# Two-layer block on one core: entry filter spread on ScalarE, first tiles normalised between the x1 additions, chunk states sorted one tile later

## What was changed

- The chunk states are sorted and transposed after row tile 16 instead of 15 (`STATES_AT`); the squares of the outputs on ScalarE follow it by one tile.
- GpSimd's eight spreads of the entry filter become eight activations on ScalarE, two per round in rounds 3 to 6 of the loop of projections. Their source moves from tC to the end of tF, and the exponentials become two activations instead of one.
- VectorE normalises the first three tiles between the x1 additions 4 to 7, where before it did so after all eight. The banks of the output projection are taken in the order 4, 5, 6, 7, 0, 2, 1, 3, and the first projection waits for six x1 additions instead of eight.
- The square roots for the middle tiles move into round 2 of the loop on ScalarE.

```diff
--- before.py
+++ after.py
@@ -32,6 +32,7 @@
 PART_ORDER = [3, 0, 1, 2]
 X1_ORDER = [NS - 1, 0, 1, NS - 2] + list(range(2, NS - 2))
 FIRST = 3
+X1_BANKS = [4, 5, 6, 7, 0, 2, 1, 3]
 GATED_AT = 6
 LO, HI = 0, 1
 HALF = H * J * HD // 2
@@ -45,7 +46,7 @@
 WB = 6
 EARLY_EXPERTS = 3
 IN_ROWS = N // ET
-STATES_AT = 15
+STATES_AT = 16
 CG, CH = 4, 8
 NG, NH = P // CG, P // CH
 GROUPS = [(0, 2), (2, 6)]
@@ -213,7 +214,7 @@
             return col.rearrange("p (h k) -> p h k", k=HD).unsqueeze(2).broadcast_to([P, H // 2, J, HD])
 
         znT, x1_acc, v_acc = tDE[:, 0:N], tDE[:, N:2 * N], tK
-        arg_h, arg_f = tC[:, 0:T * NP1], tC[:, 512:512 + NH * T]
+        arg_h, arg_f = tC[:, 0:T * NP1], tF[:, N - NH * T:N]
         toep = tC[:, 1024:1024 + NG * T]
         exp_e, carry, hpad = tC[:, 2048:2560], tC[:, 2560:2560 + NH], tC[:, 2576:2640]
         loc, enter, leave = tB, tJ, tF[:, 0:NG * CG * NP1]
@@ -665,22 +666,25 @@
                 xi = tA[:, i * SC:(i + 1) * SC]
                 dve.wait_ge(s("wo0_done"), n + 1)
                 dve.wait_ge(s("x_biased"), n + 1)
-                v.tensor_tensor(xi, ps[(4 + n) % 8][:], xi, ALU.add).then_inc(s("x1_ready"), 1)
+                v.tensor_tensor(xi, ps[X1_BANKS[n]][:], xi, ALU.add).then_inc(s("x1_ready"), 1)
                 dve.wait_ge(s("x1_ready"), n + 1)
                 last = token_stats(i, tA)
                 if n == 3:
                     link(last)
                     mean_var(first_tiles)
-                elif n == 5:
+                elif n == 4:
                     dve.wait_ge(s("std_ready"), 4)
                     invert_std(first_tiles)
                     second_var(first_tiles)
+                    normalise(TURN_ORDER[0], tA, tG).then_inc(s("xn_ready"), 1)
+                elif n == 5:
+                    dve.wait_ge(s("std_ready"), 5)
+                    second_std(first_tiles)
+                    normalise(TURN_ORDER[1], tA, tG).then_inc(s("xn_ready"), 1)
+                elif n == 6:
+                    normalise(TURN_ORDER[2], tA, tG).then_inc(s("xn_ready"), 1)
             link(last)
             mean_var(middle_tiles)
-            dve.wait_ge(s("std_ready"), 5)
-            second_std(first_tiles)
-            for m in range(FIRST):
-                normalise(TURN_ORDER[m], tA, tG).then_inc(s("xn_ready"), 1)
             dve.wait_ge(s("std_ready"), 6)
             invert_std(middle_tiles)
             second_var(middle_tiles)
@@ -764,6 +768,7 @@
             link(v.scalar_tensor_tensor(out=prob, in0=one, scalar=-4.0, in1=prob, op0=ALU.mult, op1=ALU.add))
 
             dve.wait_ge(s("filters_ready"), 1)
+            dve.wait_ge(s("enter_ready"), 2)
             for m in range(4):
                 dve.wait_ge(s("chunk_done"), m + 1)
                 n = SC if m < 3 else SC - 1
@@ -1027,17 +1032,19 @@
                     gate_out(j - 2)
                 if j >= STATES_AT + 3:
                     square_o(j - STATES_AT - 3)
+            square_o(4)
             roots(0)
-            square_o(5)
             bias_out(NT - 1)
             gate_out(NT - 2)
+            square_o(5)
             gate_out(NT - 1)
             square_o(6)
             square_o(7)
             roots(1)
 
             act.wait_ge(s("args_ready"), 1)
-            a.activation(tC[:, 0:1024], tC[:, 0:1024], ACT.Exp).then_inc(s("exps_ready"), 1)
+            a.activation(arg_h, arg_h, ACT.Exp)
+            a.activation(arg_f, arg_f, ACT.Exp).then_inc(s("exps_ready"), 1)
             link(a.activation(carry, M["polesF"], ACT.Exp, scale=float(T)))
             link(a.activation(exp_e, M["polesE"], ACT.Exp, scale=M["ago"]))
             for n in range(NH):
@@ -1058,8 +1065,16 @@
                 if n == CG - 1:
                     last.then_inc(s("filters_ready"), 1)
 
+            def spread_enter(n):
+                if n == 0:
+                    act.wait_ge(s("enter_ready"), 1)
+                    act.wait_ge(s("o_meaned"), NS)
+                last = a.activation(enter[:].rearrange("p (g a t) -> p g a t", g=NH, a=CH)[:, :, n, :],
+                                    arg_f.rearrange("p (g t) -> p g t", g=NH), ACT.Copy, scale=M["mask8"][:, n:n + 1])
+                if n == CH - 1:
+                    last.then_inc(s("enter_ready"), 1)
+
             spread_taps(0)
-            root(some_tiles(rstd, False), some_tiles(var, False), eps5, (s("var_ready"), 6), s("std_ready"))
             act.wait_ge(s("wo0_done"), NS)
 
             def start_taps(comp, m, to, banks):
@@ -1074,8 +1089,6 @@
                              ps[6].rearrange("p (t n) -> p t n", t=ST), ACT.Copy).then_inc(s("xv_ready"), 1)
 
             for n in range(NS + 2):
-                if n == 2:
-                    root(some_tiles(rstd2, False), some_tiles(var, False), eps6, (s("var_ready"), 7), s("std_ready"))
                 if 1 <= n <= NS:
                     i = TURN_ORDER[n - 1]
                     act.wait_ge(s("zn_turned"), n)
@@ -1084,16 +1097,21 @@
                 if n >= 2:
                     start_taps(2, n - 2, v_acc, [ps[0], ps[1]])
                     start_taps(1, n - 2, x1_acc, [ps[2], ps[3]])
+                if n == 2:
+                    root(some_tiles(rstd, False), some_tiles(var, False), eps5, (s("var_ready"), 6), s("std_ready"))
                 if n < NS:
                     i = TURN_ORDER[n]
                     act.wait_ge(s("xn_turned"), NS + n + 1)
-                    if n == 2:
-                        act.wait_ge(s("enter_ready"), 1)
-                    elif n == FIRST:
+                    if n == FIRST:
                         act.wait_ge(s("filters_ready"), 1)
                     a.activation(tC[:, i * SC:(i + 1) * SC], ps[4][:], ACT.Copy).then_inc(s("xnT_ready"), 1)
+                if n == 2:
+                    root(some_tiles(rstd2, False), some_tiles(var, False), eps6, (s("var_ready"), 7), s("std_ready"))
                 if n < CG - 1:
                     spread_taps(n + 1)
+                elif n < CG - 1 + 4:
+                    spread_enter(2 * (n - CG + 1))
+                    spread_enter(2 * (n - CG + 1) + 1)
                 if n >= GATED_AT:
                     take_xv(n - GATED_AT)
             for i in range(NS + 2 - GATED_AT, NS):
@@ -1471,7 +1489,7 @@
             pe.wait_ge(s("y0_gated"), 2 * NT)
             for n, i in enumerate(X1_ORDER):
                 for t in range(i * ST, (i + 1) * ST):
-                    o = ps[(4 + n) % 8][:, (t % ST) * P:(t % ST + 1) * P]
+                    o = ps[X1_BANKS[n]][:, (t % ST) * P:(t % ST + 1) * P]
                     last = t_.matmul(o, lhsT=tG[:, t * P:(t + 1) * P], rhs=F["woT"], start=True, stop=True)
                 last.then_inc(s("wo0_done"), 1)
 
@@ -1505,7 +1523,8 @@
                 if n >= 2:
                     if n == 2:
                         pe.wait_ge(late_in, 16)
-                        pe.wait_ge(s("x1_ready"), NS)
+                    if n in (2, FIRST):
+                        pe.wait_ge(s("x1_ready"), 6 if n == 2 else NS)
                     pe.wait_ge(s("znT_ready"), n - 1)
                     project1(2, n - 2, [ps[0], ps[1]])
                     project1(1, n - 2, [ps[2], ps[3]])
@@ -1561,7 +1580,7 @@
                 project1(0, m, [ps[0], ps[1], ps[4][:]])
             for k in range(NS):
                 if k == 0:
-                    pe.wait_ge(s("enter_ready"), 1)
+                    pe.wait_ge(s("enter_ready"), 2)
                     pe.wait_ge(s("seen_ready"), 1)
                     pe.wait_ge(s("xvT_ready"), NS)
                 elif k >= 2:
@@ -1844,6 +1863,7 @@
                 g.tensor_tensor(xi, xi, tB[:, i * SC:(i + 1) * SC], ALU.add).then_inc(s("x_biased"), 1)
 
             pool.wait_ge(s("ssm_in"), 16)
+            pool.wait_ge(s("inter_done"), NS + 2)
             h3, f3 = arg_h.rearrange("p (t n) -> p t n", n=NP1), arg_f.rearrange("p (g t) -> p g t", g=NH)
             g.tensor_tensor(h3, V["poles"].unsqueeze(1).broadcast_to([P, T, NP1]),
                             M["ramp"][:, 0:T].unsqueeze(2).broadcast_to([P, T, NP1]), ALU.mult)
@@ -1857,12 +1877,7 @@
                 link(g.tensor_tensor(h3[:, :, 0:n], h3[:, :, 0:n], h3[:, :, n:2 * n], ALU.add))
             link(g.tensor_tensor(hpad[:, T - 1:2 * T - 1], h3[:, :, 0], h3[:, :, 1], ALU.add))
             g.tensor_tensor(hpad[:, T - 1:T], hpad[:, T - 1:T], V["skip"], ALU.add).then_inc(s("taps_ready"), 1)
-            link(g.tensor_tensor(f3, f3, M["resF"].unsqueeze(2).broadcast_to([P, NH, T]), ALU.mult))
-            pool.wait_ge(s("o_meaned"), NS)
-            for n in range(CH):
-                last = g.tensor_tensor(enter[:].rearrange("p (g a t) -> p g a t", g=NH, a=CH)[:, :, n, :], f3,
-                                       M["mask8"][:, n:n + 1].unsqueeze(2).broadcast_to([P, NH, T]), ALU.mult)
-            last.then_inc(s("enter_ready"), 1)
+            g.tensor_tensor(f3, f3, M["resF"].unsqueeze(2).broadcast_to([P, NH, T]), ALU.mult).then_inc(s("enter_ready"), 1)
 
```

## The computation

```python
xn = layernorm(x)                                  # eps 1e-5
x  = x + delta_rule_attention(xn) + top1_ffn(xn)   # 4096 tokens, D = 128, 8 experts of 512
...
# delta_rule: S += beta * k (v - k S)^T ; o = q S ; o = rmsnorm(o) ; o @ Wo.T + bo
# top1_ffn:   y = relu(xn @ W1[e] + b1[e]) @ W2[e] + b2[e] ; y * gate

xn = layernorm(x)                                  # this is "x1" below
z  = rmsnorm(xn) @ in_proj.T                       # three components: x2, x1, v
z  = causal_conv3(z) + short_b
h  = sum_n residues[:, n] * exp(log_poles[:, n] * t)
xv = x1 * v
y  = (causal_conv(xv, h) + xv * D_skip) * x2       # long convolution over 1024 steps
y  = y @ out_proj.T + xn ; y = y + gated_mlp(rmsnorm(y))
x  = x + y + top2_ffn(xn)
```

## The kernel as it stood

| | |
|---|---|
| time, median of 3 | 807.05 us |
| profiled execution | 810.51 us, span 808.7 us |
| granted TensorE clock, mean | 0.942 of full |
| busy PE / DVE / ACT / POOL | 722.4 / 515.6 / 381.6 / 413.6 us |
| chain that ended last, by engine | PE 59%, DVE 26%, issue 5%, DMA 4%, POOL 3%, ACT 2% |

### Profiler output for the unedited kernel

How to read it: one execution, slowest core, us unless ns; L and a number is a source line. 1 busy time by engine, 2 the same in 40 slices (tenths; PEclk the granted TensorE clock), 3 DMA queues, 4 the chain that set the end, 5 groups by cost and what they waited for, 6 DMA issues and landing times.

```text
span 808.7 us, 9620 instructions
## 1 busy us (share of the span) xinstructions
PE 722.4 (89%) x3328; PEld 473.2 (59%) x3328; DVE 515.6 (64%) x819; ACT 381.6 (47%) x665; POOL 413.6 (51%) x362
## 2 busy tenths in 40 slices
PE   2999999999999777899699987486999999998997
PEld 1645555545555334788599845354885556555665
DVE  7478999999999999099433547997775100011342
ACT  1553644545455423578355325366546464554321
POOL 1027699888999999455222229333036433555000
PEclk9999999999999999999799657598899999999999
DMA  8000002004001005953610041000000000000011
GB/s 334 1 0 1 1 1 105 0 1 173 15 17 65 20 14 135 229 177 112 202 69 2 1 161 28 0 1 1 1 1 2 0 1 1 0 1 1 27 39 40
DMA packets 25679, 40.00 MB, mean 49 GB/s; under 512 B 10840, under 2 KB 18904, under 8 KB 25184
## 3 DMA queue, kind: packets, MB, share of 16 engines
q1 hardware_dynamic: 23136, 35.16, 13.7%
q0 software_dynamic: 2496, 4.24, 1.6%
HBM read 31.45 MB, written 11.91 MB: 54 GB/s over the span
## 4 chain that ended last, share of the span: by engine, by line
PE 59%; DVE 26%; issue 5%; DMA 4%; POOL 3%; ACT 2%; SPq 1%; DVEq 0%; POOLq 0%
PE state L1289 7%; PE ps L1220 6%; PE ps L1421 4%; DVE ps L535 4%; DVE tK L542 4%; PE state L1636 3%; PE state L1623 3%; PE state L1629 3%; PE ps L1645 3%; DVE tK L528 3%; PE state L1685 3%; PE ps L1676 3%; PE ps L1305 2%; DVE pred L595 2%; PE state L1380 2%
## 5 line engine op out<-in xcount | busy, mean ns | idle before, releaser
L1806 POOL TENSOR_TENSOR tI<-tJ,tDE 128x512 f32<-128x512 f32 x124 | 156.3, 1295 | 37.0 <-ACT tJ L936 36.6
L1289 PE MATMUL state<-tK,fx 128*128 128x512 f32 x256 | 127.7, 621 | 18.1 <-DVE tK L542 17.3
L936 ACT ACTIVATE tJ<-state 128x1024 f32<-128x1024 f32 x64 | 65.3, 1022 | 103.2 <-DVE tK L528 99.8
L1220 PE MATMUL ps<-tC,wt 128*128 128x512 f32 x192 | 93.0, 603 | 1.5 <-DVE tC L428 0.9
L1289 PEld LDWEIGHTS state<-tK,fx 128*128 128x128 f32 x256 | 45.6, 192 | 79.9 <-DVE tK L542 41.1
L535 DVE TENSOR_REDUCE ps<-tK 128x128 f32<-128x1024 f32 x64 | 78.3, 1224 | 1.1
L528 DVE TENSOR_TENSOR tK<-state,tFG 128x1024 f32<-128x1024 f32 x62 | 75.2, 1213 | 5.7 <-PE state L1289 4.9
L542 DVE TENSOR_TENSOR tK<-tFG,ps 128x1024 f32<-128x1024 f32 x64 | 77.7, 1214 | 1.1
L1305 PEld LDWEIGHTS ps<-fx,tI 128*128 128x128 f32 x512 | 57.3, 141 | 22.0 <-issue 21.7
L1897 POOL TENSOR_TENSOR tK<-tJ 128x512 f32<-128x512 f32 x28 | 34.6, 1266 | 62.0 <-PE ps L1645 54.4
L1305 PE MATMUL ps<-fx,tI 128*128 128x128 f32 x512 | 61.3, 273 | 3.8 <-ACT tFG L941 2.0
(11 more groups left out here) (277 smaller groups left out, 1470.4 us busy)
## 6 DMA issues: line engine op xcount, KB each, us to landing
tBH<-experts SPq DMA_DIRECT2D x12, 514.5 KB, 5.3
tDE<-experts SPq DMA_DIRECT2D x11, 514.5 KB, 3.7
xs<-blank SPq DMA_DIRECT2D x1, 2990.0 KB, 16.0
tBH<-xs SPq DMA_DIRECT2D x1, 2080.0 KB, 9.5
tA<-x SPq DMA_DIRECT2D x4, 512.0 KB, 6.7
tA<-x SPq DMA_DIRECT2D x1, 2048.0 KB, 7.8
tJ<-maps SPq DMA_DIRECT2D x2, 1024.0 KB, 11.1
tBH<-y SPq DMA_DIRECT2D x1, 2048.0 KB, 7.9
```

Source lines behind the costliest of these rows:

```text
L936: a.activation(copies[t % 2][:, hf * HALF:(hf + 1) * HALF], state[:, hf * HALF:(hf + 1) * HALF], ACT.Copy).then_inc(s(f"state_copied{hf}"), 1)
L1220: last = t_.matmul(ps[5 + n if g < 2 else 5][:], lhsT=fold0[:, tap * 3 * P + n * P:tap * 3 * P + (n + 1) * P], rhs=tC[:, g * SC + tap * P: ...
L1289: last = t_.matmul(state[:, c:c + SC], lhsT=F["nident"], rhs=outer[:, c:c + SC], start=False, stop=True, skip_group_check=True)
L1806: last = g.tensor_tensor(out, half(copies[t % 2], hf)[:, :, n * HD:(n + 1) * HD, :], q.unsqueeze(2).broadcast_to([P, H // 2, HD, HD]), ALU ...
```

## On the chip

Change in run time: -0.99%.

The kernel takes 798.17 us (median of 4 runs, 797.66 to 799.41) where the kernel before takes 806.49 us beside it (4 runs, 805.12 to 807.17): a ratio of 0.9901 with a 95% interval of 0.9883 to 0.9920, or about 8.3 us less.

A forecast was written before the change was run, and what follows sets the result against it. TensorE was taken to bound the end of the expert feed-forward, VectorE the layer norm: 807 - 4 - 4.2 - 0.5 + 1 = 799.3 us, perhaps 1 us less for a warmer TensorE, so 798.5 us, range 794.5 to 803.

The forecast's parts named there:

- the early normalisation: Layer norm behind the x1 additions: normalising three tiles earlier starts TensorE's transposes sooner and hides their latency, gaining 0.5 us.
- the tile: End of the first layer's expert feed-forward: one row tile moves into TensorE's wait before the state transposes, gaining about 4 us.
- the spread on ScalarE: Eight spreads of about 0.64 us, two per round; in the last round, where VectorE already waits, about 1 us lost.
- the last term: TensorE after the shortened wait before the state transposes: slightly warmer, which may bring 1 us more.
- The data of the states: Return from DRAM before the eight transposes: the moved tile's expert fetch precedes the state stores, but arrival should not move.
- VectorE's small mean-and-variance operations: Layer norm behind the x1 additions: without GpSimd's spread beside them, five slow operations and one of 0.52 us give back 4.2 us.
- the y rows return earlier: After the expert feed-forward: y rows leave earlier, taking GpSimd's additions and filter arguments off the path; no separate size given.

The follow-up runs named there:

- the states alone: The kernel before with the states sorted one tile later and ScalarE's squares and last gates in the new order; spread, normalisation and banks as before: 795.9 us, ratio 0.9879.

## Looking back

### Why the prediction was right, and where steps of it were not

The forecast was 798.5 us and the time is 798.17 us; the direction and the size hold. The sum behind it holds in its total and not in every term, and that the total is met within 0.4 us is in part luck: the early normalisation was taken 1.4 us too high in it, while the tile gave 0.5 us more and the spread on ScalarE cost 0.3 us less than forecast, and the last term, 1 us for a higher clock, is not shown (it makes the sum 798.3, which was given as 798.5). With the terms as measured and without that one the sum is 807 - 4.5 - 4.25 + 0.9 + 0.66 = 799.8 us, 1.6 us above the measured time.

**Main cause.** Sorting the chunk states one row tile later does two things. It puts a tile of expert work into TensorE's wait for the states (6.19 us before, 1.98 after). And it lets the y rows (the expert outputs that GpSimd adds in) be fetched about 10 us earlier, so that GpSimd is done with its filter work before VectorE takes the mean and variance. This one part, with the new order of squares and gates that goes with it, brought the kernel to 795.9 us where the kernel before took 807.1 beside it: by the medians more than the whole change. The rest of the change, without it, gave 801.8 us. How much of this is the tile and how much the order of gates was not tried. The two gains overlap, as both end the same collision between GpSimd and VectorE.

**The moved tile was to be worth about 4 us: right.** The data of the states was expected to arrive no later for it, and VectorE's copy of it starts at 395.86 us where it started at 395.54. From the copy of the states to the first x1 addition the change needs 91.8 us; two kernels with the states at the old place needed 96.3 and 96.4. That is 4.5 us. The profiled execution of the kernel before shows 100.2 there, because TensorE was at the lower granted clock some microseconds of work longer, and whoever takes the difference of the two traces reads 8.4 us.

**Without GpSimd's spread beside them, VectorE's small mean-and-variance operations were to give back 4.2 us: right in mechanism and size, wrong in what brings it.** In the kernel before, GpSimd multiplied eight blocks in 8.02 us from 499.46 us on, and five of VectorE's seven operations took 0.95 to 0.97 us each. With seven of the eight left out they took 0.17 to 0.19 us (all seven 1.24 us instead of 5.49, which is 4.25 less), the stretch from the first x1 addition to the first taps fell from 29.4 to 24.9 us, and the kernel to 800.8 us. The prediction took the move to ScalarE as the cure. It is not needed: with the states alone the spread still takes 8.02 us on GpSimd, ends 0.2 us before the first of the small operations, and they take 0.17 to 0.19 us. With the change kept and the spread put back on GpSimd the kernel took 797.1 us, no more than the change's 798.2. The prediction saw that the y rows return earlier, but did not follow this to the spread, the last link of the same chain on GpSimd.

The Trainium skill, "SBUF — State Buffer", section "Who interferes with whom", says that a VectorE instruction with two SBUF inputs, or in a mode that uses both ports, and a GpSimd instruction that reads SBUF exclude each other for a whole instruction, and that a VectorE instruction with one SBUF input outside these modes is not touched. The traces agree. Three of the five slow operations have two inputs in SBUF. The other two have one, and the trace does not show the mode that they ran in. All five took about as long as one of GpSimd's (8.02 us for eight, 1.0 each). The x1 additions, with one input in PSUM, and the statistics, with one input, ran beside the same spread in 0.69 us and 0.87 us for four, as they do without it.

**Normalising three tiles earlier was to hide the latency of TensorE's transposes, another 0.5 us: wrong.** It cost 0.9 us in the stretch from the first x1 addition to the first taps: with it the stretch took 25.5 to 26.1 us in three kernels, and 24.9 to 25.0 us in the three that normalise late and have no collision. Of VectorE's own work in it 1.4 us went, as fewer operations ran beside GpSimd. But the square root for the middle tiles was put behind tap starts that wait for TensorE's projections, and VectorE waited 2.41 us for it. With that root ahead of the tap starts the wait was 0.37 us and the stretch 24.8 us instead of 25.9. With all normalisations behind the additions, as before the change, it was 25.0 us. So in its better form the reordering is about even here: it still waits 0.37 and 1.23 us for the two square roots, which is about what it saves in work (1.4 us).

**The spread on ScalarE was to cost about 1 us: right in place, 0.66 us in size.** In the round where ScalarE also takes xv, VectorE's wait for it went from 1.27 to 1.93 us. In all four kernels with the spread on ScalarE this wait is 1.92 or 1.93 us, and in the four others 1.27 to 1.29 us.

**A higher clock after the shortened wait was to bring 1 us: not shown.** The eight transposes behind the wait took 1.09 us at full clock instead of 1.97 us at the lower level. But the next group of matmuls starts 3.1 us behind the copy of the states, where it starts 3.7 us behind it in the traced execution of before, and 2.9 and 3.0 us behind it in the two other kernels with the states at the old place.

**What stays open.** The change is 2.3 us above the states alone. The early normalisation has 0.9 of it in its stretch, and the spread on ScalarE perhaps another 0.4 to 0.7. In the single traces 1.3 us lies in the transposes of xv, which ran longer at the lower clock (6.28 us against 5.02). They took 6.3 to 6.6 us in four of the traced kernels and 5.0 to 5.3 us in the other four. That length goes with no one part of the change, and whether it belongs to these kernels or to the executions that were profiled is not known.

### What to carry to other kernels

When one engine slows another by sharing a port, first ask whether an earlier start of its work moves the collision onto operations that don't mind it; an off-path chain that hangs on a late transfer may be the cheapest thing to shift. Two remedies for one collision don't add, so each part is to be tried alone before they are shipped together: here one line and a reordered list of gates did at least as much as the whole change. And a wait on another engine's queue is as long as what stands ahead of it there: place the short operation that others wait for in front of the ones that wait themselves.

### What the runs showed of the hardware

A chain of tiny dependent operations was hit hardest by this exclusion. VectorE's 16-column operations went from 0.17 to 0.95 us, over five times, while GpSimd ran instructions of 1.0 us each; four normalisations of 128 columns went from 1.10 to 1.80 us beside one such instruction.

The same order of TensorE's instructions can differ by 4.0 us within one hundred, by where the granted clock falls and comes back: the same 32 small matmuls took 6.87 us at the lower level in one execution and 4.07 us in another, where most of them had the higher one. A difference of two single traces has to be held against the medians before it is explained.
